# Decoder layer on one core: the last four heads in units of two heads by eight batches, a new order of the tail, and a plain float32 output product

### What does this kernel compute?

```python
x = layernorm(x + self_attn(x))          # 16 heads of 128, causal
x = layernorm(x + cross_attn(x, ctx))    # 16 heads of 16, keys and values from ctx (64 wide), causal:
                                         # only the first 56 of 1500 context rows count
x = layernorm(x + ffn(x))                # 8 experts of rank 64, mixed by a softmax

# cross_attn ends with
    out = einsum('bhqk,bhkd->bqhd', attn, vh).reshape(16, 56, 256)
    return out @ Wout.T
# ffn
    alpha = softmax(relu(x @ W1 + b1) @ W2 + b2)       # (b, s, 8)
    vx    = einsum('krd,bsd->bskr', V, x)
    out   = einsum('bsk,kdr,bskr->bsd', alpha, U, vx)
```

### What was edited?

In the last group of heads a step is no longer one head for all batches, but two heads for eight batches, so that the first eight batches are through all heads after two of the four steps. The tiles of the first normalization are cut to fit (2, 1, 2 and 2 tiles). The query weights of the cross attention come early into a buffer of their own. The result z2 of the cross attention is no longer split, and its output product is one plain float32 product in place of three fp32r products. Two of the four first normalizations go from DVE to ACT. The loops over groups end one group earlier, and the order of every engine's work from there to the end is written out anew. Buffers and PSUM banks are shared out differently to allow this. The core of the diff:

```diff
         x1 = [halves(t, 0) for t in (xt_h, xt_l)]
-        z2 = [halves(t, 0) for t in (z_h, z_l)]
+        z2 = qkT
         x2 = [halves(t, KD * N) for t in (z_h, z_l)]
...
+        p2 = [raw[:, Q_, :].rearrange("p (h m) -> p h m", m=SLOT), probs[:].rearrange("p a b m -> p (a b) m"),
+              ctx_raw[:, 0:XH, :]]
+        pT2 = [flat(v)[:, at:at + HP * ROWS].rearrange("p (h n) -> p h n", h=HP) for at in (0, HP * ROWS)]
         avT = [[flat(t)[:, i * 512:(i + 1) * 512].rearrange("p (c n) -> p c n", c=KR) for i in range(2)]
...
         def on_act(layer, j):
 
-            return layer == 1 or (layer, j) in ((0, 0), (2, 0), (2, 1), (2, 2))
+            return layer == 1 or (layer, j) in ((0, 0), (0, 2), (0, 3), (2, 0), (2, 1), (2, 2))
 
...
+        def z_of_unit(t, u, r):
+
+            heads, half_ = slice(2 * (u % 2), 2 * (u % 2) + 2), slice(u // 2 * HALF, (u // 2 + 1) * HALF)
+            return t[:, heads, half_].rearrange("p h (a r m) -> p h a r m", r=2, m=S)[:, :, :, r, :]
+
+        def z_bank_unit(r):
+            return b_z[:, r, 0:HALF].rearrange("p (h a m) -> p h a m", h=2, m=S)
+
         def o_tiles(j):
             return range(2 * j, min(2 * j + 2, TILES))
+
+        def part_tiles(j):
+
+            return (range(0, 2), range(2, 3), range(3, 5), range(5, 7))[j]
+
+        def tiles_of(n):
+
+            return part_tiles(n) if n < 4 else o_tiles(n % 4)
 
         block = ctx.enter_context(nc.Block())
...
+            def evac_z_hi_unit(s, u):
+                for r in range(2):
+                    act.wait_ge(z_ready, s * 2 + r + 1)
+                    act.copy(z_of_unit(z_h, u, r), z_bank_unit(r)).then_inc(z_hi, 1)
...
-            def evac_z2_hi(p):
+            def evac_z2(p):
                 act.wait_ge(z2_ready, p + 1)
-                act.copy(z2[0][:, :, p * 2 * S:(p + 1) * 2 * S], z2_bank).then_inc(z2_hi, 1)
+                act.copy(z2[:, :, p * 2 * S:(p + 1) * 2 * S], z2_bank).then_inc(z2_evac, 1)
 
...
-            def evac_z2_lo(p):
-                dve.wait_ge(z2_hi, p + 1)
-                cols = slice(p * 2 * S, (p + 1) * 2 * S)
-                dve.tensor_tensor(z2[1][:, :, cols], z2_bank, z2[0][:, :, cols].bitcast(F32),
-                                  ALU.subtract).then_inc(z2_lo, 1)
-
...
                 moments(1, j, (out2_added, j + 1))
 
-            for u in range(PAIRS):
-                if u == 2:
-                    dve.wait_ge(w_lo[O_], 2 * NG + 2)
-                max2(u)
-                sub2(u)
-                if u >= 3:
-                    evac_z2_lo(u - 3)
-                if u >= 1:
-                    sums2(u - 1)
-                    recip2(u - 1)
-                if (j := out2_after(u - 4)) is not None:
...
-                    second_moments(j)
-
+            evac_xT(0, x1_low)
+            evac_xT(1, x1_low)
+            center(last + 3)
+            row_sums(last + 3)
+            evac_z_lo_unit(last + 2, 2)
+            max2(0)
+            sub2(0)
+            evac_z_lo_unit(last + 3, 3)
+            sums2(0)
+            recip2(0)
+            add_o_step(LAST, 2)
+            moments(0, 2, (o_added, LAST * 4 + 3))
+            max2(1)
+            sub2(1)
+            add_o_step(LAST, 3)
+            moments(0, 3, (o_added, LAST * 4 + 4))
+            evac_xT(2, x1)
+            max2(2)
...
 
+            def qk_unit(s, u):
+                batches = slice(u // 2 * NB // 2, (u // 2 + 1) * NB // 2)
+                for n in range(2):
+                    h = 2 * (u % 2) + n
+                    for m in (Q_, K_):
+                        wh, wl = qk_weights(m, h)
+                        pe.wait_ge(w_lo[m], LAST * G + h + 1)
+                        pe.wait_ge(qk_evac, s * 4 + 2 * n + m - 1)
+                        three(b_qk[m][:, 0:HALF],
+                              [((wh[:, k, :], wl[:, k, :]), (xt_h[:, k, batches, 0:S], xt_l[:, k, batches, 0:S]))
+                               for k in range(KD)]).then_inc(qk_ready, 1)
+
...
+            def pv_unit(s, u):
+
+                pe.wait_ge(pt_ready, s + 1)
+                pe.wait_ge(v_evac, NG * VT)
+                pe.wait_ge(z_hi, s * 2)
+                pe.wait_ge(z_lo, s * 2)
+                if u == 2:
+                    pe.wait_ge(v_moved, NG * 2 * VT * 16)
+                for slot, c, r in ((slot, c, r) for slot in range(PAIRS) for c in range(2) for r in range(2)):
+                    e = (2 * (u % 2) + slot // 4) * E + c * SLOT
+                    rows = slice(SLOT * r, SLOT * r + S)
+                    mm = pe.matmul(b_z[SLOT * c:SLOT * (c + 1), r, slot * S:(slot + 1) * S],
+                                   v[rows, 4 * (u // 2) + slot % 4, e:e + SLOT], pT[rows, slot, 0:S],
+                                   start=True, stop=True)
+                    if slot == PAIRS - 1 and c == 1:
+                        mm.then_inc(z_ready, 1)
+
...
+                for n, t in enumerate(part_tiles(j) if g == LAST else o_tiles(j)):
                     cols = slice(t * P, (t + 1) * P)
...
             def out2(p, j):
 
-                pe.wait_ge(z2_lo, p + 1)
-                if j > 0:
-                    pe.wait_ge(out2_added, j)
+                pe.wait_ge(z2_evac, p + 1)
+                pe.wait_ge(d_w[K_], w_landed(K_, NG))
+                pe.wait_ge(*((out2_added, j) if j > 0 else (values_placed, 8)))
                 for i, t in enumerate(o_tiles(j)):
                     cols = slice(t * P, (t + 1) * P)
-                    mm = three(b_qk[1][:, i * D:(i + 1) * D],
-                               [(tuple(z[:, k, cols] for z in z2), tuple(w[:, k, :] for w in wout))
-                                for k in range(KD)])
+                    for k in range(KD):
+                        mm = pe.matmul(b_z[:, 1, i * D:(i + 1) * D], z2[:, k, cols], wout[:, k, :],
+                                       start=(k == 0), stop=(k == KD - 1))
                 mm.then_inc(out2_ready, 1)
...
-            pe.wait_ge(w_lo[K_], (NG + 1) * G)
-            for u in range(PAIRS):
-                scores2(u)
-                if u < 2:
-                    queries(2 + u)
-                if u == 1:
-                    latent_values(5)
-                if u == 2:
-                    latent_values(6)
-                if u >= 3:
-                    pv2(u - 3)
-                if (j := out2_after(u - 4)) is not None:
-                    out2(u - 4, j)
-                if u >= 2:
-                    transposes2(u - 2)
-
-            pe.wait_ge(d_small, 48)
+            last = LAST * G
+            qk_unit(last, 0)
+            transposes(last - 1)
+            scores(last)
+            pv(last - 1, G - 1, LAST - 1)
+            values(LAST)
+            project(LAST - 1)
+
+            qk_unit(last + 1, 1)
+            transposes(last)
+            scores(last + 1)
+            pv_unit(last, 0)
+
+            qk_unit(last + 2, 2)
+            transposes(last + 1)
+            scores(last + 2)
+            pv_unit(last + 1, 1)
+            def project_part(j, n):
+
+                pe.wait_ge(z_lo, (last + 1 + n + (2 if j >= 2 else 0)) * 2)
+                if j >= 2:
+                    pe.wait_ge(xT_lo, j - 1)
+                project_heads(LAST, j, range(2 * n, 2 * n + 2), first=(n == 0), last=(n == 1))
+
+            pe.wait_ge(w_lo[O_], 2 * NG)
+            pe.wait_ge(o_added, LAST * 4)
+            project_part(0, 0)
+            project_part(1, 0)
+            project_part(0, 1)
+            project_part(1, 1)
+
+            qk_unit(last + 3, 3)
+            transpose_x(0)
+            transpose_x(1)
+            scores(last + 3)
+            transposes(last + 2)
+            queries(0)
+            queries(1)
+            pv_unit(last + 2, 2)
+            scores2(0)
+            transposes(last + 3)
+            latent_values(0)
+            pv_unit(last + 3, 3)
+            project_part(2, 0)
+            scores2(1)
+            project_part(2, 1)
+            latent_values(1)
+            project_part(3, 0)
+            project_part(3, 1)
+            latent_values(2)
+            latent_values(3)
+            transpose_x(2)
+            scores2(2)
+            transposes2(0)
+            queries(2)
+            transpose_x(3)
+            latent_values(4)
+            scores2(3)
+            latent_values(5)
+            pv2(0)
+            queries(3)
+            scores2(4)
+            transposes2(1)
+            latent_values(6)
             latent_values(7)
-            pe.wait_ge(values_placed, 7)
+            pv2(1)
+            transposes2(2)
+            scores2(5)
+            pv2(2)
+            transposes2(3)
+            out2(2, 0)
+            pv2(3)
+            transposes2(4)
+            scores2(6)
+            pv2(4)
...
```

More of the change, by code:

```diff
@@ L135, in build @@
         uw = [t[:, O_, :].rearrange("p (c n) -> p c n", c=KR) for t in (w_h, w_l)]
-        b_qk = [ps(f"b_qk{i}", [P, 512]) for i in range(2)]
+        b_2 = ps("b_qk", [P, 2, 512])
+        b_qk = [b_2[:, i, :] for i in range(2)]
```

(277 more changed lines are left out.)

290 lines of the change are left out of this document (132 added, 158 removed).

### Where does the old version spend its time?

How to read it: one execution, slowest core, us unless ns; L and a number is a source line. 1 busy time by engine, 2 the same in 40 slices (tenths; PEclk the granted TensorE clock), 3 DMA queues, 4 the chain that set the end, 5 groups by cost and what they waited for, 6 DMA issues and landing times.

```text
span 299.0 us, 8127 instructions
## 1 busy us (share of the span) xinstructions
PE 278.3 (93%) x3342; PEld 245.1 (82%) x3342; DVE 157.4 (53%) x325; ACT 150.3 (50%) x308; POOL 96.0 (32%) x120
## 2 busy tenths in 40 slices
PE   8899899999999999999999999999886787999982
PEld 4778799889999989999988999989864466898972
DVE  3667577401155550225552115555869998567665
ACT  3583567540467642067764026754546656634341
POOL 6514235600146510016631012661234334310111
PEclk9999999999999999999999999999999999999998
DMA  7885000440000351000062000020000000000021
GB/s 218 224 261 161 11 3 3 142 163 11 0 2 2 85 208 22 2 2 2 2 213 87 13 2 2 2 72 2 1 0 2 2 3 2 0 2 2 0 70 53
DMA packets 9327, 15.39 MB, mean 51 GB/s; under 512 B 3600, under 2 KB 6160, under 8 KB 9296
## 3 DMA queue, kind: packets, MB, share of 16 engines
q1 hardware_dynamic: 9152, 14.79, 16.1%
q10 hardware_dynamic: 144, 0.13, 0.1%
HBM read 13.08 MB, written 0.92 MB: 47 GB/s over the span
## 4 chain that ended last, share of the span: by engine, by line
PE 70%; DVE 10%; issue 6%; POOL 4%; ACT 4%; DMA 3%; SPq 3%; POOLq 0%; DVEq 0%; ACTq 0%
PE b_vo L971 27%; PE b_qk L971 21%; PE b_z L1050 4%; PE b_st L1033 4%; PE b_st L971 2%; PE b_z L971 2%; SPq L289 2%; DMA xraw<-xT 2%; POOL w_l L353 2%; PE b_st L1017 2%; DVE mx L886 2%; DVE raw L893 2%; DVE rs L875 1%; PE b_st L1251 1%; POOL raw L412 1%
## 5 line engine op out<-in xcount | busy, mean ns | idle before, releaser
L353 POOL TENSOR_TENSOR w_l<-raw,w_h 128x256 fp32r<-128x256 f32 (+1 forms) x50 | 45.7, 928 | 70.9 <-ACT w_h L437 61.9
L971 PE MATMUL b_qk<-xt_h,w_h 128*128 128x448 f32 x128 | 47.8, 373 | 0.9 <-DVE xt_l L802 0.9
L971 PE MATMUL b_qk<-xt_l,w_h 128*128 128x448 f32 x128 | 46.6, 364 | 0.0
L971 PE MATMUL b_qk<-xt_h,w_l 128*128 128x448 f32 x128 | 46.6, 364 | 0.0
L451 ACT COPY qT<-b_qk 128x448 f32<-128x448 f32 x32 | 17.0, 532 | 40.8 <-PE b_qk L971 39.6
L701 DVE TENSOR_TENSOR prob<-b_st,mask 120x448 f32<-120x448 f32 x16 | 10.0, 624 | 48.6 <-PE b_st L1033 48.6
L725 DVE TENSOR_TENSOR acc<-b_vo,acc 128x512 f32<-128x512 f32 (+1 forms) x16 | 10.0, 624 | 43.6 <-PE b_vo L971 43.6
L346 POOL TENSOR_TENSOR probn<-prob,rinv 120x448 f32<-120x448 f32 x16 | 15.1, 941 | 55.0 <-DVE rinv L712 55.0
L971 PE MATMUL b_vo<-w_h,z_h 128*128 128x256 f32 x112 | 31.6, 283 | 0.5 <-POOL w_l L353 0.5
L971 PE MATMUL b_vo<-w_l,z_h 128*128 128x256 f32 x112 | 31.3, 280 | 0.0
L971 PE MATMUL b_vo<-w_h,z_l 128*128 128x256 f32 x112 | 31.3, 280 | 0.0
(11 more groups left out here) (164 smaller groups left out, 629.1 us busy)
## 6 DMA issues: line engine op xcount, KB each, us to landing
raw<-weights SPq DMA_DIRECT2D x18, 512.0 KB, 5.1
acc<-x SPq DMA_DIRECT2D x1, 896.0 KB, 6.0
v<-v SPq DMA_DIRECT2D x56, 16.0 KB
raw<-weights SPq DMA_DIRECT2D x2, 384.0 KB, 9.1
out<-acc SPq DMA_DIRECT2D x3, 256.0 KB, 2.1
ctx_raw<-ctxT SPq DMA_DIRECT2D x2, 238.0 KB, 8.8
xraw<-xT SPq DMA_DIRECT2D x2, 224.0 KB, 3.4
xraw<-xT SPq DMA_DIRECT2D x1, 448.0 KB, 6.0
```

The costliest lines, as they stand in the source:

```text
L353: pool.tensor_tensor(cols(w_l), cols(raw), cols(w_h).bitcast(F32), ALU.subtract).then_inc(w_lo[m], 1)
L971: last = pe.matmul(out_, a, b, start=(start and n == 0), stop=(stop and n == len(steps) - 1), **kw)
```

### How long did it take before?

| What | us |
| --- | --- |
| time, median of 3 (lowest to highest) | 300.59 (300.32 to 300.65) |
| the profiled execution: its own time | 301.14 |
| the profiled execution: span of the trace | 299.0 |
| PE busy (share of the span) | 278.3 (93%) |
| DVE busy | 157.4 (53%) |
| ACT busy | 150.3 (50%) |
| POOL busy | 96.0 (32%) |

### What did the forecast say?

TensorE was taken to bound the kernel except from 210 to 250 us, where VectorE does. A gain of 5 to 6.5 us, less 0.5 to 1 us for the plain product, gave net about 5 us: 295.5 us, range 290.8 to 299.8.

### Did it help?

Faster: a run takes 3.3% less time than it did.

The kernel after takes 290.98 us in the median (289.78 to 291.43), the kernel before 300.62 us in the same comparison; the ratio is 0.9673, with a 95% interval of 0.9634 to 0.9712. That is 9.6 us faster by the medians; 5.1 us were forecast. The profiled execution took 291.31 us, its span is 289.6 us, and the granted clock is 0.999. Some executions of the kernels in this document fell into a slower state of the chip: the medians count them, the ratios leave them out.

The account below looks back on a forecast made before the run.

Parts of the forecast that it names:

- TensorE bounds the kernel up to 210 us, VectorE from there to 250 us, then TensorE again: Whole kernel: TensorE sets the pace to 210 us, VectorE (busy 34.99 of 40 us) to 250 us, then TensorE again.
- The 9.2 us of idle time in this stretch: From 210 to 250 us: TensorE's idle time, of which at most 9.2 us could go.
- VectorE's lighter work alone shortens its stretch by up to 4.6 us: From 210 to 250 us: eight z2 splits (3.0 us) and four normalization tiles (1.6 us) leave VectorE, saving up to 4.6 us.
- The earlier start gives another 2 to 4 us: Cross attention of the first batches starts before the last heads' second half is projected, giving another 2 to 4 us.
- The sums and moments of the last tiles take some of it back: VectorE, cross attention: sums and moments of the last two tile pairs between softmax steps reduce the gain; no separate size.
- The plain product costs 0.5 to 1 us: Output product of the cross attention: plain float32 in place of three fp32r products loses 0.5 to 1 us.
- A misplaced wait could turn the change round: ACT's or VectorE's in-order queue: 0.9 us lost in each of eight steps gives about 303 us; chance of slower 0.16.

### Why the prediction had the direction right and the size too small

**Main cause.** The kernel became 9.6 us faster because the holes in which TensorE waited for the softmax of the cross attention were filled: between 210 and 250 us it is busy for 38.7 us instead of 30.8, at the same total of products (278.1 us against 278.3). For that two things were needed together. The first is the early start: with the first two steps put off behind the projections, and TensorE kept at full clock by products of zeros, the kernel took 303.05 us, ratio 1.0059 to the kernel before (0.9996 to 1.0122), 12.1 us more than the kernel after. Up to 3.9 us of this may be a stall that the put-off order brought with it, so about 8 us, an estimate, are the start's. The second is that TensorE does not wait for the low part of z2, a wait that only the new order brings: in the old order no wait of TensorE for it stands in the list from 185 to 290 us. With the split and the three products put back in the new order TensorE waited 5.8 us for it and the ratio was 0.9870 (0.9829 to 0.9911); with the two normalizations on VectorE as well it was 0.9957 (0.9916 to 0.9998). About 3 us of the split's loss are clock that some of its executions lost. And z2 unsplit with the two normalizations on ACT, in the old order, gave 0.9979 (0.9942 to 1.0016). Neither half alone gives the 3.3%.

**Point by point.**

- *TensorE bounds the kernel up to 210 us, VectorE from there to 250 us, then TensorE again.* Right for TensorE. That VectorE's load sets the middle stretch is not borne out (next point); it is the chain of steps through all engines. The 9.2 us of idle time in this stretch were named as the most that could go, and TensorE's idle time over the span fell by just that, from 20.7 to 11.5 us. The match is luck: the stretch gave 7.8 us, the time behind 250 us 1.8, and 0.5 was lost before 210 us. The Trainium skill, page "Perfetto Trace Analysis", section "Optimization Strategy", says that a kernel whose most-contended engine changes over time may gain by interleaving those regimes; the trace agrees, with 7.8 us more of TensorE's work beside a VectorE as full as before (35.3 us against 35.0).
- *VectorE's lighter work alone shortens its stretch by up to 4.6 us.* Wrong. The sum counted eight splits of z2 in the stretch, where the trace has five (1.9 us), and took VectorE's load for its length. In the old order the same relief took 2.4 us off VectorE there, but the eight steps of the cross attention still spread over 27.5 us, from first to last scores, and the kernel gained 0.2%, within the interval's reach of none. In the kernel before, TensorE's largest waits were for the division on POOL (2.8 us) and the copies on ACT (2.3 us), links of the same chain.
- *The earlier start gives another 2 to 4 us.* This is the step that failed: the term was mis-sized. It took the gain to be how much earlier VectorE's last step ends. That was nearly right for VectorE: the last score product came 2.3 us earlier (243.0 us against 245.4). But the end is set by TensorE, and TensorE had by then done 7.8 us of products that used to follow. Putting the two steps off with the clock kept cost 12.1 us, about 8 without the stall named above: twice the term or more.
- *The sums and moments of the last tiles take some of it back.* Not seen: they stand between the softmax steps on VectorE, the steps spread from 27.5 to 36.9 us, and TensorE was idle for 1.35 us in all from 210 to 250 us, because it had other products for the time.
- *The plain product costs 0.5 to 1 us.* Close: 1.73 us for two tiles against 1.41 us, 1.1 us for seven. What was left out is what it buys in the new order: no wait for a low part. With eight operations on as many elements on VectorE, slower ones than the split's, but nobody waiting for them, the kernel took 292.62 us, 1.6 us more than without (2.4 by the ratios); with the real split 298.25 us.
- *A misplaced wait could turn the change round.* It did not in this order. How near it lies is shown by the kernel with the first two steps put off and the clock not kept, 304.69 us, ratio 1.0164 (1.0133 to 1.0196).

What stays open: the units of two heads by eight batches were not undone by themselves, so what they give apart from the order is not known; the steps were put off in one order, which had a stall of its own; the low part of z2 was put back in one set of places, and a better one may wait less.

### What carries over to other kernels?

When one engine's stretch stands between two stretches of another, count the gain of interleaving by the idle time of the engine that sets the end, and not by how much earlier the other engine finishes; the products that move forward are the gain, and the chain may even grow longer. Then price the two conditions apart: an early start, and no short operation on the busy engine's queue for which the bounding engine waits. Here eight operations on VectorE cost 1.6 to 2.4 us as a load, and eight shorter ones (0.4 us each, behind others of 1.1 us) cost 5.9 us where TensorE waited for them, some 3 us of it by the lost clock.

### What did the runs show of the hardware?

TensorE's granted clock fell within this kernel's variants. With the first two steps of the cross attention put off behind the projections, TensorE was busy for 0.60 of the 2 us from 222 to 224 us and idle for 2.73 us on end, and the clock stood at 0.50, 1.2 GHz, from 226 to 238 us; in the kernel before, idle times of up to 1.25 us between 210 and 250 us left it at 1.00. The Trainium skill, page "TensorE: Matmul & The Clock Gate", section "What's actually happening", says that the clock is gated by how busy TensorE has been; the trace agrees, with score products of 1.74 us against 0.93. A wait can so cost more than its length. With the split of z2 put back, TensorE was busy for 0.30 of the 2 us from 242 to 244 us, and the clock stood at 0.50 from 246 to 248 us; executions of this kernel at a mean clock of 0.995 took 294.3 to 295.5 us, and others at 0.983 to 0.989 took 298.0 to 298.3 us. In the put-off kernel, products of zeros in the holes brought the mean clock from 0.973 back to 0.997, and gave 1.6 us by the medians, 3.2 by the ratios.

A plain float32 product of 256 columns took 0.43 us (1.73 us for four), and three fp32r products 0.35 us (1.41 us for twelve): for a value that would first have to be split, the plain one can be the cheaper way.
